# The attention units of a transformer block in a new order, with tiled mixing and router products

**Profiler page.** One profiled execution on the slowest core, in us unless ns is written; L12 is line 12 of the kernel. 1 busy time (PEld: TensorE's weight loads), 2 busy tenths in 40 slices (PEclk: granted clock), 3 DMA queues, 4 the chain that ended last, 5 costly groups with the idle time before them and its releaser, 6 DMA issues. The chain is left out here.

```text
span 1997.5 us, 34542 instructions
## 1 busy us (share of the span) xinstructions
PE 1903.2 (95%) x11900; PEld 1590.3 (80%) x11901; DVE 889.2 (45%) x1586; ACT 532.7 (27%) x899; POOL 512.5 (26%) x613
## 2 busy tenths in 40 slices
PE   7999998999999987999999999999999999999997
PEld 5777776777777766888888888888878999999996
DVE  5776767676676673651221212121224333333321
ACT  3222222323222233311111111111114333333322
POOL 2350422224050400006550000000003444444442
PEclk9999999999999988999999999999999999999999
DMA  5021211121111133310210101010206555554443
GB/s 162 23 70 61 66 56 56 55 65 60 61 65 53 46 130 116 107 64 1 64 40 26 63 0 63 0 64 1 108 23 197 119 118 104 105 116 79 74 80 47
DMA packets 70859, 140.31 MB, mean 70 GB/s; under 512 B 16258, under 2 KB 17154, under 8 KB 70626
## 3 DMA queue, kind: packets, MB, share of 16 engines
q1 hardware_dynamic: 52770, 101.47, 15.1%
q0 software_dynamic: 17984, 37.38, 10.6%
HBM read 86.05 MB, written 52.83 MB: 70 GB/s over the span
## 5 line engine op out<-in xcount | busy, mean ns | idle before, releaser
L948 PE MATMUL pt<-xb_hi,s_hi 128*128 128x512 f32 x704 | 275.6, 392 | 6.9 <-DVE s_lo L1107 6.9
L950 PE MATMUL pt<-xb_hi,s_lo 128*128 128x512 f32 x704 | 275.3, 391 | 0.0
L949 PE MATMUL pt<-xb_lo,s_hi 128*128 128x512 f32 x704 | 275.3, 391 | 0.0
L1123 DVE TENSOR_TENSOR hidden<-hidden,pt 128x512 f32<-128x512 f32 x88 | 60.5, 688 | 451.1 <-ACT hidden L894 451.0
L1335 PE MATMUL pu<-e_hi,xgT_hi 128*128 (+1 forms) x568 | 190.8, 336 | 3.1 <-DVE xgT_lo L1415 3.1
L894 ACT ACTIVATE hidden<-pt 128x512 f32<-128x512 f32 x88 | 52.6, 598 | 510.1 <-PE pt L950 510.1
L1337 PE MATMUL pu<-e_hi,xgT_lo 128*128 (+1 forms) x568 | 184.0, 324 | 0.0
L1336 PE MATMUL pu<-e_lo,xgT_hi 128*128 (+1 forms) x568 | 183.5, 323 | 0.0
L948 PEld LDWEIGHTS pt<-xb_hi,s_hi 128*128 128x128 f32 x704 | 132.9, 189 | 34.6 <-issue 7.0
L1430 DVE TENSOR_TENSOR e_hT_lo<-pu,e_hT_hi 128x384 fp32r<-128x384 f32 x71 | 39.5, 556 | 261.7 <-ACT e_hT_hi L1312 261.7
L949 PEld LDWEIGHTS pt<-xb_lo,s_hi 128*128 128x128 f32 x704 | 132.9, 189 | 27.5
(11 more groups left out here) (226 smaller groups left out, 3993.5 us busy)
## 6 DMA issues: line engine op xcount, KB each, us to landing
e_raw<-in_expert_w SPq DMA_DIRECT2D x14, 704.0 KB, 4.9
big<-in_shared_w SPq DMA_DIRECT2D x11, 768.0 KB, 4.2
x<-in_x SPq DMA_DIRECT2D x32, 256.0 KB, 2.8
x_rows<-x SPq DMA_DIRECT2D x32, 256.0 KB, 2.0
xf_rows<-xf SPq DMA_DIRECT2D x32, 256.0 KB, 2.0
xf_T<-xfT SPq DMA_DIRECT2D x32, 256.0 KB, 2.0
rows<-xf_T SPq DMA_DIRECT2D x32, 256.0 KB, 4.2
x1s<-x_rows SPq DMA_DIRECT2D x32, 256.0 KB, 5.0
```

The costliest lines, as they stand in the source:

```text
L948: pe.matmul(out, lh, rh, start=first, stop=False)
L949: pe.matmul(out, lh, rl, start=False, stop=False)
L950: return pe.matmul(out, ll, rh, start=False, stop=last)
L1123: v.tensor_tensor(hid[j][:], hid[j][:], F2[j][:], ALU.mult).then_inc(s_h, 1)
```

**Old kernel.**

- median of 3 executions: 2001.03 us (1997.79 to 2001.61)
- the profiled execution: 1999.3 us, its span 1997.5 us
- TensorE (PE) busy: 1903.2 us, 95% of the span
- VectorE (DVE) busy: 889.2 us, 45%
- ScalarE (ACT) busy: 532.7 us, 27%
- GpSimd (POOL) busy: 512.5 us, 26%
- PE busy in 40 equal slices, tenths: 7999998999999987999999999999999999999997
- granted PE clock in the same slices, tenths: 9999999999999988999999999999999999999999

**Reference program.**

```python
H = x @ W.T + scalings[a] * ((x @ A[a].T) @ Bm[a].T)     # a = itok_B_0_6, one adapter per sequence
x = x + attention(H)                                     # Wq, Wk, Wv, rope, causal softmax, PV, Wo
w = L0_cond2_weights[itok_B_1_198]                       # one 64 x 64 matrix per sequence
xf = einsum('bct,bcd->bdt', x, w)                        # mixes the 64 tokens of a sequence
router = xf @ gate_w.T                                   # top 2 of 8 experts
out = x + experts(xf) + sigmoid(xf @ shared_gate_w.T) * shared(xf)
```

**Change tried.**

`schedule` goes; each engine gets a program of its own (`opening`, `window`, `closing`), with 5, 5, 4 and 3 dense groups in the four windows of a block. In a window TensorE does the `mixT` of the unit before, `PV`, the scores of the next unit, the router of the unit before, a dense group, `wo`, further dense groups, `mix`, and the last dense group in two halves around the next unit's `PT`. The copies of V from PSUM move from VectorE to ScalarE. The mixing, one 128 x 128 block-diagonal matmul on 512 columns, becomes four on tiles of 64 x 64 and 256 columns; the router, four accumulating matmuls with `xfT` as weights, becomes four products of 32 rows each that share no output, copied, transposed and summed by a reduction.

```diff
+WINDOWS = [range(XA, KG), range(KG, QG + 1), range(QG + 1, VG + 1), range(VG + 1, GROUPS)]
+X_LOAD = [(), (0, 1), (2, 3), ()]
+X_SPLIT = [(), (), (0, 1), (2, 3)]
...
+        DB = [ctx.enter_context(nc.psum_tensor(f"ps{i}", [P, 512], F32)) for i in range(2)]
+        OX = ctx.enter_context(nc.psum_tensor("ps_ox", [P, 2, 512], F32))
+        OB, XB = OX[:, 0, :], OX[:, 1, :]
 
...
+        def following(dense, attn, u):
+
+            return (*attn, u + 1) if u + 1 < UNITS else (*dense, 0)
+
+        def drive(eng, opening, window, closing):
 
             last = NBLK // 2 - 1
-            step((0, 0), None, (0, 1))
-            step((0, 1), (0, 0), (1, 0))
+            opening((0, 0), (0, 1))
+            for u in range(UNITS):
+                window((0, 1), (0, 0), (1, 0), u, (0, 0, u - 1) if u else None)
             with eng.Fori(1, last) as ii:
-                step((ii, 0), (ii - 1, 1), (ii, 1))
-                step((ii, 1), (ii, 0), (ii + 1, 0))
-            step((last, 0), (last - 1, 1), (last, 1))
-            step((last, 1), (last, 0))
-            step(None, (last, 1))
+                for u in range(UNITS):
+                    window((ii, 0), (ii - 1, 1), (ii, 1), u, (ii - 1, 1, u - 1))
+                for u in range(UNITS):
+                    window((ii, 1), (ii, 0), (ii + 1, 0), u, (ii, 0, u - 1))
+            for u in range(UNITS):
+                window((last, 0), (last - 1, 1), (last, 1), u, (last - 1, 1, u - 1))
+            for u in range(UNITS):
+                window((last, 1), (last, 0), None, u, (last, 0, u - 1))
...
+                    else:
+                        if k == VG and isinstance(ii, int) and ii == 0 and p == 0:
+                            act.wait_ge(s_vzero, 1)
+                        for bb in range(2):
+                            tokens = bank[bb * T:(bb + 1) * T, :].rearrange("t (m e d) -> t m e d", e=2, d=DH)
+                            for e in range(2):
+                                last = act.activation(V[e * T:(e + 1) * T, k - VG, bb, :, e * DH:(e + 1) * DH], tokens[:, :, e, :], ACT.Copy)
+                        last.then_inc(s_free[bank_of(p, k)], 1)
...
                 def mix(jj, q, u):
                     act.wait_ge(s_mix, unit(jj, q, u, 1, 1))
                     positive(act, s_mixT, unit(jj, q, u))
-                    positive(act, s_xfst, unit(jj, q, u, 16))
-                    act.activation(xf[:], XB[:], ACT.Copy).then_inc(s_xfe, 1)
+                    positive(act, s_xfst, unit(jj, q, u, 32))
+                    act.activation(xf[:], OX[:, :, 0:HALF], ACT.Copy).then_inc(s_xfe, 1)
...
+                def router(jj, q, u):
+                    act.wait_ge(s_rt, unit(jj, q, u, 1, 1))
+                    act.activation(parts[:], XB[:, 0:P], ACT.Copy).then_inc(s_rtp, 1)
...
+                def window(dense, attn, ahead, u, prev):
+                    nxt = following(dense, attn, u)
+                    groups = WINDOWS[u]
+                    if u:
+                        evict(*dense, groups[0] - 1)
+                    if prev:
+                        mixT(*prev)
+                    oT(*attn, u)
+                    if prev:
+                        router(*prev)
+                    if not u:
+                        evict(*attn, GROUPS - 1)
+                    evict(*dense, groups[0])
+                    exp(*nxt, 0)
+                    exp(*nxt, 1)
+                    for k in groups[1:-1]:
+                        evict(*dense, k)
+                    mix(*attn, u)
+                    if ahead:
+                        for c in X_SPLIT[u]:
+                            xsplit(*ahead, c)
+                    PTc(*nxt, 0)
+                    PTc(*nxt, 1)
+
...
+                def mm(ii, p, k, chunks=range(KD)):
                     b = bank_of(p, k)
                     out = DB[b][:]
-                    positive(pe, s_free[b], bank_uses(ii, p, k))
+                    head, tail = chunks[0] == 0, chunks[-1] == KD - 1
+                    if head:
+                        positive(pe, s_free[b], bank_uses(ii, p, k))
...
+                    lora = HG <= k < KG
+                    last = three(out, pairs, more=lora or not tail, before=not head)
+                    if tail and lora:
+                        if k == HG:
+                            need("B", ii, p)
+                            pe.wait_ge(s_xalo, blk(ii, p, 1, 1))
+                        last = three(out, [((B_hi[:, m], B_lo[:, m]), (xa_hi[:], xa_lo[:]))], before=True)
+                    if tail:
+                        last.then_inc(s_dense, 1)
...
                 def mix(jj, q, u):
                     pe.wait_ge(s_x1, unit(jj, q, u, 1, 1))
-                    if isinstance(jj, int) and jj == 0 and q == 0 and u == 0:
-                        pe.wait_ge(s_zero, 3)
+                    positive(pe, s_rte, unit(jj, q, u))
                     pe.wait_ge(s_mw[u % 2], unit_half(jj, q, u, 32) + 32)
-                    pe.matmul(XB[:], mixw[u % 2][:], x1[u % 2][:], start=True, stop=True).then_inc(s_mix, 1)
+                    pe.sem_inc(s_mixgo, 1)
+                    for h in range(2):
+                        for m in range(2):
+                            rows = slice(m * T, (m + 1) * T)
+                            mm = pe.matmul(OX[h * T:(h + 1) * T, m, 0:HALF], mixw[u % 2][rows, :],
+                                           x1[u % 2][rows, h * HALF:(h + 1) * HALF], start=True, stop=True)
+                    mm.then_inc(s_mix, 1)
 
                 def mixT(jj, q, u):
                     pe.wait_ge(s_xfe, unit(jj, q, u, 1, 1))
-                    for c in range(KD):
-                        mm = pe.transpose(XB[:, c * P:(c + 1) * P], xf[:, c * P:(c + 1) * P], ident[:])
+                    turned = XB.rearrange("p (h k s t) -> p h k s t", h=2, k=2, s=2)
+                    for k in range(2):
+                        for m in range(2):
+                            mm = pe.transpose(turned[:, :, k, m, :], xf[:, m, k * P:(k + 1) * P], ident[:])
                     mm.then_inc(s_mixT, 1)
 
                 def router(jj, q, u):
                     pe.wait_ge(s_xfTe, unit(jj, q, u, 1, 1))
                     for c in range(KD):
-                        mm = pe.matmul(XB[:, 0:E + 1], xfT[:, c, :], gate[:, c, :], start=(c == 0), stop=(c == KD - 1))
+                        mm = pe.matmul(XB[c * GP:(c + 1) * GP, 0:P], gate[:, c, :], xfT[:, c, :], start=True, stop=True)
                     mm.then_inc(s_rt, 1)
 
-                run(pe, {"dense": dense, "scores": scores, "PT": PTp, "PV": PV, "wo": wo, "mix": mix,
-                         "mixT": mixT, "router": router})
+                def turn_router(jj, q, u):
+                    pe.wait_ge(s_rtp, unit(jj, q, u, 1, 1))
+                    pe.transpose(OB[:, 0:P], parts[:], ident[:]).then_inc(s_rtt, 1)
+
...
+                def window(dense, attn, ahead, u, prev):
+                    nxt = following(dense, attn, u)
+                    groups = WINDOWS[u]
+                    if prev:
+                        mixT(*prev)
+                    PV(*attn, u)
+                    scores(*nxt)
+                    if prev:
+                        router(*prev)
+                    mm(*dense, groups[0])
+                    wo(*attn, u)
+                    if prev:
+                        turn_router(*prev)
+                    for k in groups[1:-1]:
+                        mm(*dense, k)
+                    mix(*attn, u)
+                    mm(*dense, groups[-1], range(0, KD // 2))
+                    PTp(*nxt, 0)
+                    PTp(*nxt, 1)
+                    mm(*dense, groups[-1], range(KD // 2, KD))
+
+                def closing(jj, q):
+                    for u in range(UNITS):
+                        if u:
+                            wo(jj, q, u - 1)
+                            turn_router(jj, q, u - 2)
+                        if u + 1 < UNITS:
+                            scores(jj, q, u + 1)
+                        if u:
+                            PTp(jj, q, u, 0)
+                            PTp(jj, q, u, 1)
+                            mix(jj, q, u - 1)
+                        mixT(jj, q, u - 1)
+                        PV(jj, q, u)
+                        router(jj, q, u - 1)
+                    wo(jj, q, UNITS - 1)
+                    turn_router(jj, q, UNITS - 2)
+                    mix(jj, q, UNITS - 1)
+                    mixT(jj, q, UNITS - 1)
+                    router(jj, q, UNITS - 1)
+                    turn_router(jj, q, UNITS - 1)
...
-
-                        if k == VG and isinstance(ii, int) and ii == 0 and p == 0:
-                            dve.wait_ge(s_vzero, 1)
-                        dve.wait_ge(s_dense, blk(ii, p, GROUPS, k + 1))
-                        for bb in range(2):
-                            tokens = DB[b][bb * T:(bb + 1) * T, :].rearrange("t (m e d) -> t m e d", e=2, d=DH)
-                            for e in range(2):
```

(195 more changed lines are left out.)

101 lines of the change are left out of this document (49 added, 52 removed).

**Estimate beforehand.** The prediction took TensorE, with its gaps before the mixing, to bound the attention stage. Its terms, 24 + 7 + 29 + 10 = 70 us, gave 1931 us, between 1914 and 1957 us, with a 0.93 chance of faster.

**After the run.** Change in run time: -4.0%.

The kernel after took 1921.66 us (median of 4 runs, 1920.93 to 1922.12), the kernel before 2001.32 us beside it: a ratio of 0.9599 with a 95% interval of 0.9584 to 0.9614, 79.7 us less. Nearly all of it comes from the attention stage. Its last TensorE instruction ended at 760.61 + 1.06 = 761.7 us before and at 684.30 + 0.47 = 684.8 us after, 76.9 us earlier, and the spans differ by 1997.5 - 1920.2 = 77.3 us.

A forecast was written before the change was run, and what follows sets the result against it.

The forecast's parts named there:

- The step that gaps in TensorE set the time where the change acts, and that the order removes them: Attention stage, first 790 of 2000 us: TensorE sets the time, and most gaps, 4.6 us in 100 us, go.
- 24 us of waits: TensorE's gaps in the attention stage: 4.6 us in 100 us, over 640 us, is 29 us, of which 24 us taken.
- 7 us of clock: TensorE in the attention stage: half of the missing clock, 0.02 of 640 us, returns with the gaps.
- The reading that the mixing waits once in every unit: Attention stage: once in a unit the mixing waits for VectorE to add the output product to x, 30.2 us over 20 waits.
- The step that the tiled forms save 0.9 us a unit, 29 us in all: TensorE: tiled mixing takes half of 1.13 us, router shrinks from 1.06 to about 0.65 us; 29 us over 32 units.
- The step that the V copies only move, with room on ScalarE, so that they add nothing to the sum: V copies, 421 ns each on VectorE, move to ScalarE, 27.81 us busy in 100 us, but stand ahead of exponentials.
- The step that the end of the stage becomes 10 us shorter, as its first softmax is already done: End of the attention stage, TensorE busy 32.97 of 40 us at clock 0.92: an estimated 10 us less.
- The sum of 70 us: Whole kernel: 24 us waits, 7 us clock, 29 us tiled forms and 10 us end of stage, together 70 us less.
- The way to the other side, tiles that do not overlap and a new wait of over 2 us in each unit: Mixing 1 us dearer, waits from fixed ScalarE and VectorE order, gaps stay: about 2020 us; chance of slower 0.05.

**Why the prediction was right, and where its parts were not.**

The main cause is the order of work on TensorE. In the old order it stopped in two of the four units of a block for about 2 us ahead of the mixing, until VectorE had added the output product to x, because VectorE had the next unit's softmax, a rope step or V copies ahead of that addition. In the new order the scores are computed before a dense group and the output product, and one to three more dense groups stand before the mixing, so VectorE is done when TensorE arrives: the wait before the mixing went from 30.2 us to 0.8 us and a block from 90.7 to 80.6 us. With the mixing moved back right behind the output product, and nothing else changed, the kernel took 2015.13 us against 1921.66 us; with the scores moved back behind the output product it took 1958.61 us. Two smaller parts were undone alone as well: the relief of VectorE from the V copies is worth 23 us, TensorE's saved work 14 us. The costs of undoing one part do not add up to the 79 us: each part alone brings back a wait that the others cannot cover.

**The step that gaps in TensorE set the time where the change acts, and that the order removes them: right, in mechanism and in size.** Forecast were 24 us of waits and 7 us of clock (half of 0.02 of 640 us is 6.4). Over six blocks TensorE's idle time fell from 4.9 to 1.2 us a block, some 25 us in seven blocks. The granted clock rose from 0.98 to 1.00: before, five stretches of 3.4 us at half clock lie in the six blocks, which cost at most 1.4 us a block, 10 us in seven; after, there is none. The reading that the mixing waits once in every unit was too simple: there were 20 waits in 32 units, and the long ones stood in two units of a block.

**The step that the tiled forms save 0.9 us a unit, 29 us in all: wrong by half.** The forms brought 14 us between the two kernels that differ in them alone, and the mixing next to nothing: from the dense matmul ahead of it to the second one behind it, 1.25 us instead of 1.32. The step took a row's duration, 1.13 us, for the time that the mixing keeps TensorE. Tiles did overlap, eight instructions start to start with their successor in 0.59 us, but TensorE also pays for going into them: the dense matmul ahead is followed after 0.32 us instead of 0.23. The Trainium skill says, on "TensorEngine Tiling (Array Packing)", under Key Properties of the Tiling Modes, that a change of the tiling mode drains the engine; the 0.09 us ahead of the tiles agree with it, as a dense matmul is followed after 0.33 us by the scores on 32 x 64 tiles (388.51 to 388.84 us before) and after 0.23 us by a transposition of full size (397.40 to 397.63 us after). The first dense matmul behind the tiles holds its successor for 0.34 us, but that is not the tiles' own cost: behind that transposition it is 0.32 us (398.42 to 398.74). What the forms saved was the router's, 0.92 to 0.35 us, less 0.11 us for its transposition.

**The step that the V copies only move, with room on ScalarE, so that they add nothing to the sum: right on ScalarE, and it missed what VectorE gains.** With the copies back on VectorE in the otherwise changed kernel it took 1944.92 us, 23 us more, with the second half of the probabilities 2.02 us late in the window with three V groups. So the gaps would not all have gone without this move.

**The step that the end of the stage becomes 10 us shorter, as its first softmax is already done: right for the end, and it left out where that softmax went.** From the last dense matmul on, the end took 44.9 us instead of 58.0, 13.1 us less. But the first unit's scores and softmax now stand in the opening, which became 6.6 us longer, with one wait of 4.3 us. Both together are worth 6.5 us.

**The sum of 70 us: near the measured 79.7 by luck in part.** The forms and the opening fell some 21 us short of their terms. About as much came from what the sum does not have. Matmuls that the change does not touch start 0.227 us apart instead of 0.232 to 0.234, by an estimate 1.7 us a block and 12 us in all; the cause is open, as the quicker kernels share only a changed set of buffers that no run changes alone. Of the 10.1 us by which a block became shorter, the waits are 3.6, the clock at most 1.4, the forms 2.0 and this quicker step 1.7; the rest, some 1.4 us, stays open. A part of it is that idle time undercounts a stop: the last dense matmul before a stop starts at 397.94 us, the next would follow after 0.23 us, at 398.17, and the mixing starts at 400.18, a loss of 2.0 us of which the profile shows 1.84 as idle, as the last matmul still counts as busy. With the old mixing and router in the new order, the kernel took 1935.58 us, 63 us less than before; that number holds the waits, the clock, the opening and end, the relief of VectorE and these 12 us, and is not the order's alone. The order alone was not run.

**The way to the other side, tiles that do not overlap and a new wait of over 2 us in each unit: did not come.** The new waits inside the blocks are those of the first scores of a block for GpSimd's last rope step, 1 us a block.

A cheaper change to the same end fails: with the addition moved ahead in VectorE's queue alone, in the old order, the kernel took 2023.00 us, 23.7 us more than before. The wait moved to the transposition of the probabilities, 35.0 us in 36 waits. What VectorE has to do between scores and transposition needs TensorE work to run behind.

**What to carry to other kernels.**

When an engine waits for the result of another, look at what stands in that engine's queue ahead of the result, and put independent work of the waiting engine between the two; moving the result up the queue passed the wait to the next consumer here. Read the cost of a stop, or of a new instruction form, from start to start between the same neighbours, not from durations or idle columns. A wait hides those behind it, so undo one part of a new order at a time before crediting it, and compare the steps of work that no part touches: a run can carry a gain that is not its own.

**What the runs showed of the hardware.**

In the six blocks of the kernel before, the granted clock fell with no stop longer than 2.3 us: a mixing after 2.27 us of idle took 2.07 us, another after 1.84 us of idle 1.13 us. From 422.5 us on, in the longer of these stops, the granted clock was 0.50 for 3.4 us, the level of 1.2 GHz. With the mixing right behind the output product, a stop of 3.37 us was followed by dense matmuls 0.43 us apart, where 0.23 us is usual.

VectorE's subtractions with two operands in SBUF were sometimes far slower. VectorE's timeline of the kernel after, the same two subtractions in two windows, and GpSimd's timeline at the first:

```profile
382.83 3.44 DVE L708 TENSOR_TENSOR x_lo<-rows,x_hi 128x512 fp32r<-128x512 f32 x2
...
398.38 1.29 DVE L708 TENSOR_TENSOR x_lo<-rows,x_hi 128x512 fp32r<-128x512 f32 x2 [1.69 <-ACT x_hi L346]
```

```profile
382.32 1.73 POOL L489 TENSOR_TENSOR big<-big,sin 128x512 f32<-128x512 f32 x1
384.13 1.59 POOL L493 TENSOR_TENSOR big<-big,rows 128x512 f32<-128x512 f32 x1
```

The two took 3.44 us while GpSimd worked on the rope, and 1.29 us when it did not. The Trainium skill, "SBUF — State Buffer", SBUF: two separate sides, says that such a VectorE operation and a GpSimd operation lock a shared port pair for a whole instruction; these two rows agree with it, but no run here takes GpSimd away.
